# An mLSTM of two tiles of 128: a state of the first tile in place of the block of first keys with second queries

## What was changed

For a second query s and a first key t the decay splits into a factor of the key and a factor of the query. The change weights the first tile's keys with their factor (`keys_weighted`, GpSimd), sums keys times values and ones into a state, four heads at a time (`state_sum`, TensorE), keeps each head's own rows of it (`state_own`, VectorE), multiplies the second tile's turned queries with it (`across_sum`, TensorE), scales each query (`across_scale`, VectorE) and adds this to the heads of the second tile (`h_sum`, VectorE). The middle block of D, its scores and its product with the values go. The two factors come from two new gate rows and one more exponential, the queries from one more copy of a transpose. A mask `own_head` is made once. The diff, cut:

```diff
-        D = sb("D", [P, ND, 7, P])
+        D = sb("D", [P, ND, 4, P])
+        xT_last = sb("xT_last", [P, 2, EC, P])
+        key_weighted, state, across = sb("key_weighted", [P, E]), sb("state", [P, 2, 4 * VW]), sb("across", [P, NH, VW])
+        own_head, two_scales = sb("own_head", [P, 4, VW]), sb("two_scales", [P, 2, TPB, NH])
 
         def head_blocks(j, i):
-            return D[:, j % ND, 4 * i:4 * i + 3, :].rearrange("p k n -> p (k n)")
+            return D[:, j % ND, 2 * i:2 * i + 2, :].rearrange("p k n -> p (k n)")
...
                 dve.scalar_tensor_tensor(out=w["stack"][32:32 + NH, :], in0=M_row[:], scalar=-1.0, in1=F[:], op0=ALU.mult,
-                                         op1=ALU.subtract).then_inc(s["stack_rdy"], 1)
+                                         op1=ALU.subtract)
+                dve.tensor_scalar(w["stack"][64:64 + NH, 0:P], a_row[:, 0:P], M_row[:, P - 1:P], None, ALU.subtract)
+                dve.tensor_scalar(w["stack"][64:64 + NH, P:S], M_row[:, P:S], M_row[:, P - 1:P], -1.0, ALU.subtract, ALU.mult
+                                  ).then_inc(s["stack_rdy"], 1)
...
                 d = head_blocks(j, i)
-                dve.scalar_tensor_tensor(out=d, in0=psS[i][:, 0:BLK], scalar=DH ** -0.5, in1=d,
+                dve.scalar_tensor_tensor(out=d, in0=psS[i][:, 0:S], scalar=DH ** -0.5, in1=d,
                                          op0=ALU.mult, op1=ALU.mult).then_inc(s["C_rdy"], 1)
+
+            def state_own(b, p, m):
+
+                dve.wait_ge(s["st_mm"], 2 * b + m + 1)
+                wait_count(dve, s["across_mm"], 2 * b + m)
+                if b == 0 and m == 0:
+                    dve.wait_ge(s["own_made"], 3)
+                dve.tensor_tensor(state[:], psX[p][:, 0:8 * VW].rearrange("p (g n) -> p g n", g=2),
+                                  own_head[:].rearrange("p h d -> p (h d)").unsqueeze(1).to_broadcast([P, 2, 4 * VW]), ALU.mult
+                                  ).then_inc(s["st_ev"], 1)
+
+            def across_scale(b, p, m):
+
+                hs = slice(8 * m, 8 * m + 8)
+                dve.wait_ge(s["across_mm"], 2 * b + m + 1)
+                dve.wait_ge(s["two_rdy"], b + 1)
+                wait_count(dve, s["h_ev1"], 4 * b)
+                dve.tensor_tensor(across[:, hs, :], psX[1 - p][:, 0:8 * VW].rearrange("p (h d) -> p h d", h=8),
+                                  two_scales[:, p, 1, hs].unsqueeze(2).to_broadcast([P, 8, VW]), ALU.mult).then_inc(s["across_ev"], 1)
+
+            def h_sum(b, p, g=None):
+
+                hs = slice(0, NH) if g is None else slice(4 * g, 4 * g + 4)
+                dve.wait_ge(s["h_ev"], 4 * b + hs.stop // 4)
+                dve.wait_ge(s["across_ev"], 2 * b + 1 + (hs.stop > 8))
+                h = h_raw[:, p, 1, hs, :]
+                dve.tensor_tensor(h, h, across[:, hs, :], ALU.add).then_inc(s["h_ev1"], 4 if g is None else 1)
...
+                dve.wait_ge(s["h_ev1"], 4 * (b + 1))
...
+                    if k == 5:
+                        state_own(b, p, 0)
+                    if k == 7:
+                        across_scale(b, p, 0)
+                        state_own(b, p, 1)
+                    if k == 9:
+                        across_scale(b, p, 1)
+                    if prev and k == 3:
+                        h_sum(b - 1, q)
...
-                        if k in (9, 12):
-                            dve.wait_ge(s["h_ev"], 4 * b + k // 3 - 2)
-                            rows.head_variance(dve, k // 3 - 3)
+                        if k in (8, 11, 15):
+                            h_sum(b, p, (8, 11, 15).index(k))
+                        if k in (10, 13):
+                            dve.wait_ge(s["h_ev1"], 4 * b + k // 4 - 1)
+                            rows.head_variance(dve, k // 4 - 2)
...
+            def keys_weighted(b, p):
+
+                pool.wait_ge(s["two_rdy"], b + 1)
+                pool.wait_ge(s[f"ctx_in{p}"], 16 * (b // 2 + 1))
+                wait_count(pool, s["st_mm"], 2 * b)
+                pool.tensor_tensor(key_weighted[:].rearrange("p (h d) -> p h d", h=NH),
+                                   ctx_in[:, p, 0, :].rearrange("p (h d) -> p h d", h=NH),
+                                   two_scales[:, p, 0, :].unsqueeze(2).to_broadcast([P, NH, DH]), ALU.mult).then_inc(s["key_w"], 1)
...
+                    if j == 0:
+                        keys_weighted(b, p)
...
+                if f == 1:
+                    wait_count(act, s["across_mm"], 2 * (b - 1))
+                    act.activation(xT_last[:, p], psX[(1 - p + f) % 2][:].rearrange("p (c n) -> p c n", c=EC), ACT.Copy
+                                   ).then_inc(s["x_last"], 1)
...
+                if b >= 2:
+                    act.wait_ge(s["across_ev"], 2 * (b - 1))
+                act.activation(two_scales[:, p, :, :], v[:, :, 64:64 + NH], ACT.Exp).then_inc(s["two_rdy"], 1)
...
-                act.activation(d[:, 0:S], e, ACT.Exp, bias=aT[:, p, 0, h:h + 1])
-                last = act.activation(d[:, S:BLK], e[:, P:S], ACT.Exp, bias=aT[:, p, 1, h:h + 1])
+                act.activation(d[:, 0:P], e[:, 0:P], ACT.Exp, bias=aT[:, p, 0, h:h + 1])
+                last = act.activation(d[:, P:S], e[:, P:S], ACT.Exp, bias=aT[:, p, 1, h:h + 1])
...
             def key_turn(b, p, nxt, f):
                 pe.wait_ge(s["k_hat"], b + 1)
-                if nxt:
-                    pe.wait_ge(s["lo"], 4 * b + 7 + f)
-                elif f == 0:
-                    pe.wait_ge(s["kt_ev"], 2 * b)
-                else:
-                    pe.wait_ge(s["en_rdy"], b + 1)
+                pe.wait_ge(s["across_ev" if f else "st_ev"], 2 * b + 2)
...
                 for lt, rt in ((cT_hi, xT_hi), (cT_hi, xT_lo), (cT_lo, xT_hi)):
-                    for col, t0 in ((0, 0), (S, P)):
+                    for t0 in (0, P):
                         for i in range(2):
                             r = slice(32 * ((2 * j + i) % 4), 32 * ((2 * j + i) % 4) + 32)
-                            mm = pe.matmul(psS[i][:, col:col + S - t0], lt[p][r, c, t0:t0 + P], rt[p][r, c, t0:S],
-                                           start=(lt is cT_hi and rt is xT_hi and col == 0), stop=(lt is cT_lo and col == S),
+                            mm = pe.matmul(psS[i][:, t0:t0 + P], lt[p][r, c, t0:t0 + P], rt[p][r, c, t0:t0 + P],
+                                           start=(lt is cT_hi and rt is xT_hi and t0 == 0), stop=(lt is cT_lo and t0 == P),
                                            skip_group_check=True)
                 mm.then_inc(s["S_mm"], 1)
 
...
                 va, C = w["v_aug"], head_blocks(j, i)
                 pe.matmul(psH[:, o:o + VW], C[:, 0:P], va[:, p, 0, h, :], start=True, stop=True)
                 o += 4 * VW
-                pe.matmul(psH[:, o:o + VW], C[:, P:S], va[:, p, 0, h, :], start=True, stop=False)
-                pe.matmul(psH[:, o:o + VW], C[:, S:BLK], va[:, p, 1, h, :], start=False, stop=True).then_inc(s["CV_mm"], 1)
+                pe.matmul(psH[:, o:o + VW], C[:, P:S], va[:, p, 1, h, :], start=True, stop=True).then_inc(s["CV_mm"], 1)
+
+            def state_sum(b, p, nxt, m):
+
+                pe.wait_ge(s["key_w"], b + 1)
+                pe.wait_ge(s["v_cp"], b + 1)
+                if m:
+                    pe.wait_ge(s["st_ev"], 2 * b + 1)
+                elif nxt:
+                    pe.wait_ge(s["lo"], 4 * b + 7)
+                else:
+                    pe.wait_ge(s["kt_ev"], 2 * b)
+                for g in (2 * m, 2 * m + 1):
+                    mm = pe.matmul(psX[p][:, g % 2 * 4 * VW:(g % 2 + 1) * 4 * VW], key_weighted[:, g * P:(g + 1) * P],
+                                   w["v_aug"][:, p, 0, 4 * g:4 * g + 4, :].rearrange("p h d -> p (h d)"), start=True, stop=True)
+                mm.then_inc(s["st_mm"], 1)
+
+            def across_sum(b, p, nxt, m):
+
+                pe.wait_ge(s["st_ev"], 2 * b + m + 1)
+                pe.wait_ge(s["x_last"], b + 1)
+                if m:
+                    pe.wait_ge(s["across_ev"], 2 * b + 1)
+                elif nxt:
+                    pe.wait_ge(s["lo"], 4 * b + 8)
+                else:
+                    pe.wait_ge(s["en_rdy"], b + 1)
+                for g in (2 * m, 2 * m + 1):
+                    mm = pe.matmul(psX[1 - p][:, g % 2 * 4 * VW:(g % 2 + 1) * 4 * VW], xT_last[:, p, g, :], state[:, g % 2, :],
+                                   start=True, stop=True)
+                mm.then_inc(s["across_mm"], 1)
...
+                    if k == 4:
+                        state_sum(b, p, nxt, 0)
+                    if k == 6:
+                        across_sum(b, p, nxt, 0)
+                        state_sum(b, p, nxt, 1)
+                    if k == 8:
+                        across_sum(b, p, nxt, 1)
...
```

(36 more changed lines are left out.)

## The program it belongs to

```python
ig = (x @ Wi + bi).transpose(0, 2, 1)[..., None]
fg = (x @ Wf + bf).transpose(0, 2, 1)[..., None]
log_f = jax.nn.log_sigmoid(fg)
log_f_cum = jnp.concatenate([jnp.zeros((b, nh, 1, 1), q.dtype), jnp.cumsum(log_f, axis=2)], axis=2)
fg_mat = log_f_cum - jnp.transpose(log_f_cum, (0, 1, 3, 2))
log_fg = jnp.where(ltr, fg_mat[:, :, 1:, 1:], -jnp.inf)
log_D = log_fg + jnp.transpose(ig, (0, 1, 3, 2))
max_log_D = jnp.max(log_D, axis=-1, keepdims=True)
D = jnp.exp(log_D - max_log_D)
qk = jnp.einsum('bhsd,bhtd->bhst', qh, kh) / jnp.sqrt(dh)
C = qk * D
normalizer = jnp.maximum(jnp.abs(C.sum(-1, keepdims=True)), jnp.exp(-max_log_D))
h = jnp.einsum('bhst,bhtd->bhsd', C / (normalizer + EPS), vh)
```

## Baseline

| | before |
|---|---|
| profiled execution, its own time | 1230.55 us |
| span of the trace | 1228.8 us |
| PE busy | 1176.7 us, 96%, 7141 instructions |
| PE weight load busy | 936.3 us, 76% |
| DVE busy | 912.6 us, 74% |
| ACT busy | 760.3 us, 62% |
| POOL busy | 630.5 us, 51% |
| granted TensorE clock, mean | 0.994 |
| first and last L425 (weighting of D) | 32.4 and 332.0 us |

### Profiler output for the unedited kernel

One profiled execution on the slowest core, in us unless ns is written; L12 is line 12 of the kernel. 1 busy time (PEld: TensorE's weight loads), 2 busy tenths in 40 slices (PEclk: granted clock), 3 DMA queues, 4 the chain that ended last, 5 costly groups with the idle time before them and its releaser, 6 DMA issues.

```text
span 1228.8 us, 21976 instructions
## 1 busy us (share of the span) xinstructions
PE 1176.7 (96%) x7141; PEld 936.3 (76%) x7141; DVE 912.6 (74%) x1846; ACT 760.3 (62%) x1769; POOL 630.5 (51%) x617
## 2 busy tenths in 40 slices
PE   4999999999979999989999999999999999999998
PEld 3788888888734444468888888888888888888886
DVE  7678888878778889898776676676666766766753
ACT  4787777776378888876654564455545545545541
POOL 5224788988678987453434433444334334333431
PEclk9999999999999999999999999999999999999999
DMA  5675445343855775533110010101100100101000
GB/s 169 235 231 170 125 160 189 129 137 108 169 121 146 204 216 115 137 107 107 39 39 26 24 39 30 38 21 34 41 27 26 38 21 26 38 30 39 1 18 17
DMA packets 117703, 110.19 MB, mean 90 GB/s; under 512 B 67456, under 2 KB 82304, under 8 KB 117376
## 3 DMA queue, kind: packets, MB, share of 16 engines
q1 hardware_dynamic: 117632, 109.30, 30.3%
HBM read 70.48 MB, written 24.12 MB: 77 GB/s over the span
## 4 chain that ended last, share of the span: by engine, by line
PE 58%; POOL 7%; DVE 3%; issue 2%; ACT 2%; DMA 1%; POOLq 0%; ACTq 0%; DVEq 0%
PE bank L2353 45%; PE bank L2398 5%; PE bank L2379 2%; PE bank L1659 2%; POOL f_xc L1277 1%; PE bank L1311 1%; PE bank L1307 1%; POOL planes L1522 1%; POOL planes L1525 1%; DMA f_hT<-f_hq 1%; PE bank L2436 1%; PE bank L2362 1%; ACT pr L2248 0%; POOL f_r L1515 0%; DVE f_h L1433 0%
## 5 line engine op out<-in xcount | busy, mean ns | idle before, releaser
L2248 ACT ACTIVATE pr<-bank,s_nbias,q_scale 128x256 f32<-128x256 f32 x256 | 141.2, 561 | 133.1 <-DVE s_nbias L1960 132.4
L2148 POOL TENSOR_TENSOR pr<-pr,p_rden 128x512 f32<-128x512 f32 x64 | 99.0, 1547 | 191.4 <-DVE p_rden L1964 191.4
L2137 POOL TENSOR_TENSOR q_sq<-q_raw 128x512 f32<-128x512 f32 x64 | 68.5, 1071 | 149.8 <-ACT q_raw L2236 149.8
L1972 DVE TENSOR_TENSOR pT_lo<-bank,pT_hi 128x512 fp32r<-128x512 f32 x128 | 82.6, 686 | 62.7 <-ACT pT_hi L2257 62.7
L425 DVE SCALAR_TENSOR_TENSOR D<-bank,D 128x384 f32<-128x384 f32 x128 | 70.6, 553 | 46.5 <-PE bank L1007 38.1
L2353 PE MATMUL bank<-wo_hi,oT_hi 128*128 128x512 f32 x256 | 103.4, 404 | 0.0
L2353 PE MATMUL bank<-pool_r,a_xT_hi 128*128 128x512 f32 x256 | 100.9, 394 | 0.0
L2236 ACT ACTIVATE q_raw<-bank 128x512 f32<-128x512 f32 x64 | 38.3, 599 | 100.7 <-PE bank L2353 100.5
L2353 PE MATMUL bank<-wo_hi,oT_lo 128*128 128x512 f32 x256 | 100.2, 391 | 0.0
L2144 POOL TENSOR_TENSOR q_scale<-q_me,neg_half 128x4 f32<-128x4 f32 x64 | 65.1, 1017 | 68.3 <-DVE q_me L1943 68.3
L2353 PE MATMUL bank<-wo_lo,oT_hi 128*128 128x512 f32 x256 | 99.8, 390 | 0.0
(11 more groups left out here) (330 smaller groups left out, 3742.2 us busy)
## 6 DMA issues: line engine op xcount, KB each, us to landing
w_stage<-in_L_ffn_w SPq DMA_DIRECT2D x48, 512.0 KB, 4.0
w_int_scratch<-w_stage_int SPq DMA_DIRECT2D x24, 256.0 KB, 2.3
x_res<-in_x SPq DMA_DIRECT2D x8, 512.0 KB, 6.2
ctx_in<-in_ctx SPq DMA_DIRECT2D x8, 512.0 KB, 5.6
kT_scratch<-kT_out SPq DMA_DIRECT2D x8, 512.0 KB, 3.4
v_scratch<-v_out SPq DMA_DIRECT2D x8, 512.0 KB, 4.5
planes<-in_L_ffn_pweight SPq DMA_DIRECT2D x16, 256.0 KB, 3.4
planes<-in_L_ffn_nweight SPq DMA_DIRECT2D x16, 256.0 KB, 3.9
```

The source lines that it names most:

```text
L1972: dve.tensor_tensor(pT_lo[:, j, :], psP[j][:], pT_hi[:, j, :].bitcast(F32), ALU.subtract).then_inc(s["p_lo"], 1)
L2137: pool.tensor_tensor(q_sq[:], q_raw[:], q_raw[:], ALU.mult).then_inc(s["q_sq"], 1)
L2148: pool.tensor_tensor(pr[:, GH // 2:], pr[:, GH // 2:], rden[:, GH // 2:].unsqueeze(2).to_broadcast([P, GH // 2, S]), ALU.mult).then_inc(s[ ...
L2248: last = act.activation(pr[:, h, :], psS[h // 2][:, (h % 2) * S:(h % 2 + 1) * S], ACT.Exp, bias=nbias[:, h:h + 1], scale=q_scale[:, p, h:h ...
```

## Forecast, written ahead of the run

TensorE was taken to set the pace of eight mLSTM windows, with VectorE and GpSimd coming up near 33 us once it lost 5. Eight windows at about 3 us less 2 for the tail save 22 us: 1214 us, range 1200 to 1235.

## Measured

Run time went up by 3.3%.

The changed kernel took 1275.5 us (median of 4 runs, 1266.5 to 1279.2), the kernel before 1234.4 us beside it: a ratio of 1.033, with a 95% interval of 1.028 to 1.039. It is slower by 41 us. The profiled execution is the fastest of these (1266.5 us); it has a span of 1263.8 us, 35 us more than before.

The account below looks back on a forecast made before the run.

Parts of the forecast that it names:

- the step that a window ends where the busiest engine's work ends: mLSTM windows: TensorE loses 5 us, VectorE and GpSimd come up near 33 us, most windows take 34.5 us.
- the other side: mLSTM windows: TensorE waits behind a 3.1 us GpSimd pass or VectorE chain; 6 us stalls, 1244 us; slower 0.11.
- the clock: TensorE in the mLSTM windows: the prediction gives no change of clock and no cost for one.
- TensorE's saving: Each mLSTM window: value product and shorter scores go, eight matmuls come; net TensorE loses 5 us.
- The term for the scores: TensorE, each window: half of the score matmuls go from 256 to 128 columns, saving about 2.5 us.
- The product with the values: TensorE, each window: the middle product with the values goes, saving 6.2 us.
- The eight new matmuls: TensorE, each window: eight fp32 matmuls of 132 columns add 0.4 to 0.5 us each, 3.1 to 4 us.
- The weighting of D: VectorE, each window: narrows by a third, which takes at most 3.0 of 8.9 us.
- the four passes, the sum and the two gate rows: VectorE, each window: passes over 264 columns, sum over 528 and gate rows add nearly 3 us.
- GpSimd and ScalarE: Each window: GpSimd gets a 512-column product, half of 1.9 us, at 32.1 busy; ScalarE loses about a microsecond.
- The last: Eighth mLSTM window: little gain, since its tail gets extra sums; 2 us taken off for the tail.

## Looking back

### Why the prediction was wrong

The prediction was 1214 us, in a range of 1200 to 1235; the kernel took 1275.5 us, 41 us more than before.

**The main cause.** In each of five windows, an instruction of VectorE that TensorE waits for, or one ahead of it, ran into a GpSimd pass over 128x1024 that had just started (the weighting of the finished heads), took 2.4 to 2.5 us instead of 0.4 to 0.7, and left TensorE waiting for 2.7 us in one piece or for 0.5 and 1.8 us close together; after that TensorE's granted clock was at half (1.2 GHz) for 6.8 to 23.9 us. Half clock rose from 14.3 to 99.5 us; 65 us of it followed these five waits. With that one pass left out the changed kernel took 1233.1 us, 42 us less, while the kernel before took 1231.3 us without it, 2 us less. The clock's part was shown by itself: with twelve matmuls that add zero put where TensorE idles in seven windows, and the collision left as it was, the changed kernel took 1249.0 us; with the same matmuls in the middle of the window 1292.7 us.

**Where the prediction failed: the step that a window ends where the busiest engine's work ends.** The prediction took 5 us of a window of 37.5 us from TensorE, saw VectorE and GpSimd come up behind it near 33 us, and read the window as 34.5 us. The windows took 37.0 to 44.2 us. The prediction did name the other side, TensorE made to wait behind a GpSimd pass or a VectorE chain, and priced it at the stall alone, 6 us a window and 1244 us in all, with 0.11 for slower. What was missing is what a stall of TensorE costs beyond its own length: the clock was a term put at nothing. A stall of 2.7 us was followed by 13.7 us at half clock, and 2.5 us more of VectorE work in each of seven windows of the kernel before (17.5 us in all) cost 48 us in the fastest of four executions and more in the others. The kernel before kept its even pace of 37.5 us with a TensorE that the others seldom kept waiting: from 36 to 325 us it waited at most 0.5 us at a time for VectorE and 0.9 us for ScalarE, and its clock never fell; right after a longer wait, 1.8 us before 329.3 us, it did, for 3.4 us. No length of wait that the clock bears comes out of these runs: in one window of the changed kernel 10.2 us at half clock followed waits of 0.4 and 0.6 us, and with the zero-adding matmuls waits of 1.4 us passed without a fall. Why the clock fell there and not here stays open.

**TensorE's saving, predicted at 5 us a window, was 1 to 1.3.** With GpSimd's pass left out and the clock at 1.00, TensorE was busy for 35.6 to 36.0 us a window against 36.9 before. The term for the scores was the worst: 2.5 us were expected from half of the matmuls going from 256 to 128 columns. Before, the three passes of a pair of heads started at 216.82, 217.11 and 217.34 us and the next work at 217.65; after, at 217.99, 218.27, 218.49 and 218.81. That is 0.83 against 0.82 us, 0.1 us a window. The busy times that the prediction subtracted (2.6 against 1.8 us) overlap, as matmuls are pipelined, so their difference was not time saved. What stayed is the number of weight loads, twelve for a pair, 183 to 187 ns each before and after; that they set the pace was not tested. The Trainium skill has a weight load's time follow the 128 columns loaded, not the 32 rows ("TensorE: Matmul & The Clock Gate", section "LDWEIGHTS (loading the stationary operand)"); by that rule, the trace agrees, with 187 ns on 32 rows and 190 ns on 128. The product with the values was sized at 6.2 us and gave 0.22 to 0.23 us a head by the start times, 3.7 us. The eight new matmuls were sized at 3.1 to 4 us and took about 2.1: each two of them 0.37 to 0.78 us from start to start.

**VectorE was sized nearly right, and its busy time still misled.** The weighting of D fell from 8.9 to 6.7 us (at most 3.0 were expected); the four passes, the sum and the two gate rows came to 2.9 us (nearly 3 were expected). So VectorE has 0.7 us more of its own work a window. With GpSimd's pass left out it showed busy for 35.4 us against 31.9, and some of the difference is waiting: the new sum of the heads took 2.55 us in four windows instead of 0.7, always right after GpSimd's residual sum (the finished heads added to the layer's input, 2.4 us) had started. The profile counts as busy what an instruction is held up by GpSimd, and that part changes with the order of starts. So VectorE's busy time, five microseconds below TensorE's, did not say how much later VectorE could get.

**GpSimd and ScalarE** came out as expected: the keys' pass took 1.04 us, and ScalarE was busy for 26.6 against 27.8 us a window.

**Where the saving would have gone.** With the pass at the windows' end left out, the first seven windows took 259.3 us against 265.0, so 0.8 us a window was saved where 3 were predicted. The last took 40.5 against 34.7 us, so the small gain was given back there. In it VectorE's new sum of the heads took 1.86 us behind GpSimd's residual sum of 2.37 us, ScalarE waited 4.5 us for it, TensorE waited 3.1 us for ScalarE, and 10.2 us at half clock followed. No run took that sum away, so the size of its part is not shown.

### What to carry to other kernels

In this kernel TensorE set the pace, and its clock stayed up while it had work waiting. Before taking work from such an engine, look for what it will then wait for, allow for each new wait the half-clock stretch that may follow it (3.4 to 23.9 us here), and see whether the chain that it waits for runs into a long GpSimd pass. Price a matmul that gets shorter by start-to-start times in the timeline, not by busy time, and before believing that a busy TensorE is working at full speed, read the granted clock and what the same matmul takes in two stretches (417 and 664 ns here).

### What was not expected of the hardware

- The order of start decides who pays for a collision of VectorE and GpSimd: with VectorE 0.35 us ahead it took 0.93 us (0.89 with the pass left out) and GpSimd's pass 2.83 us (2.37 alone); with GpSimd 0.12 to 0.7 us ahead VectorE took 2.4 to 2.5 us (0.42 or 0.68 alone) and GpSimd's pass 2.34 to 2.54 us.
- The size of VectorE's instruction matters little in it: one on 16x256 (0.42 us alone) that started 0.12 us after GpSimd's pass took 2.50 us, one on 128x1024 (0.68 us alone) that started 0.67 us after it took 2.42 us. Both ended 0.3 to 0.6 us after the pass.
- After waits of TensorE of 1.8 to 2.7 us its clock stayed at half for 6.8 us in some windows and for 13.7 or 23.9 us in others, though it showed busy nearly all of that time (13.2 of 13.7 us, 23.5 of 23.9 us). In the profiled execution of the kernel before with 2.5 us more of VectorE work a window, one such stretch lasted 47.8 us and one 51.2 us.
- A clock that fell did not need a long wait: 10.2 us at half clock followed waits of 0.4 and 0.6 us in one window of the changed kernel.
- A score pass on 32 rows gained nothing from half the columns: 0.22 to 0.29 us from start to start with 256 and with 128.
